# Queries of the later layers kept feature-major and turned by VectorE's block transposes, with attention in another PSUM tensor

**Profile.** The page is one execution under the profiler, slowest core; times in us unless marked ns, Lnnn a source line. Parts: engine busy times, 40 slices in busy tenths (PEclk is TensorE's granted clock), DMA queues, the critical chain, the costliest instruction groups (busy, mean ns, idle before and its releaser), DMA issues.

```text
span 588.1 us, 12233 instructions
## 1 busy us (share of the span) xinstructions
PE 574.6 (98%) x4157; PEld 512.2 (87%) x4157; DVE 488.7 (83%) x831; ACT 434.7 (74%) x764; POOL 326.8 (56%) x396
## 2 busy tenths in 40 slices
PE   7999999999999999999999999999999999999997
PEld 7899888888978989889889898898898898888887
DVE  4887898979878888889889888888898788788675
ACT  2679595875876877868868768768778687687762
POOL 6897145656853863441451542433524767877663
PEclk9999999999999999999999999999999999999999
DMA  8409242323323344445444435445452442432202
GB/s 268 120 12 327 75 161 82 128 91 124 130 86 118 104 130 144 120 132 164 124 136 156 128 127 164 110 154 151 113 164 68 120 148 83 126 130 62 79 37 108
DMA packets 75374, 73.57 MB, mean 125 GB/s; under 512 B 27312, under 2 KB 65584, under 8 KB 75312
## 3 DMA queue, kind: packets, MB, share of 16 engines
q1 hardware_dynamic: 72688, 68.51, 37.1%
q0 software_dynamic: 2048, 4.20, 2.4%
q10 hardware_dynamic: 576, 0.09, 0.1%
HBM read 40.26 MB, written 32.51 MB: 124 GB/s over the span
## 4 chain that ended last, share of the span: by engine, by line
PE 75%; POOL 8%; issue 5%; DVE 4%; DMA 3%; ACT 3%; SPq 1%; another core or an unknown queue 0%; ACTq 0%; DVEq 0%; POOLq 0%
PE psY L538 24%; PE psH L432 6%; PE psT L580 6%; PE psH L433 6%; PE psH L434 6%; PE psS L612 6%; PE psM L592 6%; PE psT L427 5%; PE psT L646 5%; PE psS L481 2%; POOL gate L2130 1%; POOL qsm L2176 1%; DMA turned<-through 1%; POOL gate L2111 1%; POOL rstd L2079 1%
## 5 line engine op out<-in xcount | busy, mean ns | idle before, releaser
L538 PE MATMUL psY<-w_all,hid 128*128 128x128 f32 x1504 | 183.4, 275 | 1.5 <-DVE hid L1599 0.8
L538 PEld LDWEIGHTS psY<-w_all,hid 128*128 128x128 f32 x1504 | 177.0, 192 | 4.9 <-issue 2.3
L1599 DVE TENSOR_TENSOR hid<-psH,hsl 128x512 f32<-128x512 f32 x191 | 126.9, 678 | 17.5 <-ACT hsl L990 16.3
L990 ACT ACTIVATE hsl<-psH 128x512 f32<-128x512 f32 x191 | 108.1, 591 | 36.4 <-PE psH L434 32.7
L2176 POOL TENSOR_TENSOR qsm<-qe,qrec 128x1024 f32<-128x1024 f32 x24 | 46.5, 1938 | 107.9 <-DVE qrec L1675 107.9
L2154 POOL TENSOR_TENSOR xn_lo<-xn,xn_hi 128x512 fp32r<-128x512 f32 x48 | 60.7, 1285 | 66.7 <-ACT xn_hi L1062 65.2
L432 PE MATMUL psH<-xn_hi,w_hi 128*128 128x512 f32 x191 | 85.7, 449 | 1.0 <-DVE hid L1599 1.0
L1028 ACT ACTIVATE xh<-X,shift,rstd 128x128 f32<-128x128 f32 x188 | 77.0, 483 | 7.5 <-POOL shift L2083 7.2
L433 PE MATMUL psH<-xn_hi,w_lo 128*128 128x512 f32 x191 | 75.6, 396 | 0.0
L434 PE MATMUL psH<-xn_lo,w_hi 128*128 128x512 f32 x191 | 75.3, 394 | 0.0
L2079 POOL TENSOR_TENSOR rstd<-veps,minus_half 128x8 f32<-128x8 f32 x44 | 73.3, 1666 | 0.0
(11 more groups left out here) (163 smaller groups left out, 997.5 us busy)
## 6 DMA issues: line engine op xcount, KB each, us to landing
through<-turn SPq DMA_DIRECT2D x22, 512.0 KB
turn<-through SPq DMA_DIRECT2D x88, 128.0 KB
through<-blocks SPq DMA_DIRECT2D x20, 512.0 KB
turned<-through SPq DMA_DIRECT2D x80, 128.0 KB
wb<-expert_rows SPq DMA_DIRECT2D x40, 128.0 KB, 2.0
sorted_x<-blocks SPq DMA_DIRECT2D x5, 512.0 KB, 5.5
xs_xsT<-sorted_x SPq DMA_DIRECT2D x40, 64.0 KB, 2.4
sorted_y<-ys SPq DMA_DIRECT2D x10, 256.0 KB, 2.4
```

The lines of the kernel that those rows point to most:

```text
L538: last = nc.tensor.matmul(tile(psY, t), tile(hid[:, c, :], t), w2_all[:, n // NBATCH, c, :], start=(c == 0 and t == 0), stop=(c == NC - 1) ...
L990: nc.scalar.activation(hsl[:, i % 2, :], psH[:, i % 2, :], ACT.Copy, scale=SLOPE) \
L1599: nc.vector.tensor_tensor(hid[:, i % NC, :], psH[:, i % 2, :], hsl[:, i % 2, :], ALU.max) \
```

**Old kernel.**

| What | Before |
| --- | --- |
| time, median of 3 runs | 590.46 us (589.13 to 591.93) |
| span of the profiled execution (its own time is not listed apart) | 588.1 us |
| busy: TensorE / VectorE / ScalarE / GpSimd | 574.6 / 488.7 / 434.7 / 326.8 us |
| the same, share of the span | 98% / 83% / 74% / 56% |
| granted TensorE clock, mean | 1.000 |

**Reference program.**

```python
def linear_attn(q, k, v):
    q = softmax(q, axis=-1)                     # over the 16 features of a head
    k = softmax(k, axis=-2)                     # over the 1024 tokens
    context = einsum('bhnd,bhne->bhde', k, v)
    return einsum('bhnd,bhde->bhne', q, context)

for i in range(6):
    xn = layernorm(x, ln1_w[i], ln1_b[i])
    q, k, v = (heads(xn @ w[i]) for w in (wq, wk, wv))
    x = unite(linear_attn(q, k, v)) @ wo[i] + bo[i] + x
    xn = layernorm(x, ln2_w[i], ln2_b[i])
    hdn = xn @ w1[i]
    x = where(hdn >= 0, hdn, 0.01 * hdn) @ w2[i] + x
out = x_in + x * silu(expert(layernorm(x_in)) * top_weight)
```

**Change tried.** For items 4 to 23 the queries are computed feature-major in two products of 512 tokens. VectorE turns the 32x32 blocks of the result from PSUM into SBUF, takes the head maxima from there, and GpSimd subtracts them; after exponential, sum and scaling VectorE turns the blocks again into the operand of attention. TensorE's transposes and ScalarE's copy of them are gone for these items. Their attention goes to psM, which also holds the queries, instead of psT. Each round trip of a transposed array through DRAM is split in two steps, and the order of the steps is new on every engine; the core of the diff follows, with the repeated slots of TensorE and VectorE.

```diff
         def attention_bank(n):
-            return bank_pair(psH) if in_front(n) else psT[:, :]
+            if in_front(n):
+                return bank_pair(psH)
+            return psT[:, :] if n < NBATCH else psM[:, :]
 
 
...
-            def feature_major1(n):
+            def put1(n):
 
                 if there(n) and n >= NBATCH:
                     k = turned_before1(n)
                     sp.wait_ge(sig("blocks1_ready"), k + 1)
                     wait(sp, "turned1_ready", 16 * NQ * k)
                     sp.dma_start(through1, blocks1[:, :]).then_inc(sig("through1_ready"), 16)
-                    sp.wait_ge(sig("through1_ready"), 16 * (k + 1))
+
+            def take1(n):
+
+                if there(n) and n >= NBATCH:
+                    sp.wait_ge(sig("through1_ready"), 16 * (turned_before1(n) + 1))
                     wait(sp, "xnT_ready", n)
                     quadrants(turned1, through1, "turned1_ready")
 
...
-            def feature_major2(n):
+            def put2(n):
 
                 if there(n) and 0 < n < ITEMS - 1:
                     k = turned_before2(n)
                     sp.wait_ge(sig("blocks2_ready"), k + 1)
                     wait(sp, "turned2_ready", 16 * NQ * k)
                     sp.dma_start(through2, blocks2).then_inc(sig("through2_ready"), 16)
-                    sp.wait_ge(sig("through2_ready"), 16 * (k + 1))
+
+            def take2(n):
+
...
                     pe.wait_ge(sig("xnT_ready"), n + 1)
-                    if n > 0 and in_front(n - 1):
+                    if n > 0 and (in_front(n - 1) or n > NBATCH):
                         pe.wait_ge(sig("expkT_ready"), n)
                     else:
                         wait(pe, "x1_added", n)
@@ -585,12 +629,21 @@
 
                 if there(n):
                     pe.wait_ge(sig("xnT_ready"), n + 1)
-                    wait(pe, "qe_ready", n)
-                    if n == 3:
-                        pe.wait_ge(sig("place_step"), 2)
-                    for t in range(NT):
-                        last = nc.tensor.matmul(tile(psM, t), tile(xnT, t), wq_all[:, n // NBATCH, :],
-                                                start=True, stop=True)
+                    if in_layer0(n):
+                        wait(pe, "qe_ready", n)
+                        if n == 3:
+                            pe.wait_ge(sig("place_step"), 2)
+                        for t in range(NT):
+                            last = nc.tensor.matmul(tile(psM, t), tile(xnT, t), wq_all[:, n // NBATCH, :],
+                                                    start=True, stop=True)
+                    else:
+                        if n == NBATCH:
+                            pe.wait_ge(sig("qe_ready"), NBATCH)
+                        else:
+                            pe.wait_ge(sig("x1_added"), n)
+                        for h in (0, 1):
+                            last = nc.tensor.matmul(psM[:, h * HALF:(h + 1) * HALF], wq_all[:, n // NBATCH, :],
+                                                    xnT[:, h * HALF:(h + 1) * HALF], start=True, stop=True)
                     last.then_inc(sig("q_done"), 1)
 
...
             def slot(s):
-                attention(s - 2)
-                output(s - 4, 4)
-                output(s - 4, 5)
-                output(s - 4, 6)
-                output(s - 4, 7)
-                if group_of(s) is not None:
-                    apply_expert(group_of(s))
-                hidden(s - 3, 0)
-                hidden(s - 3, 1)
-                keys(s - 1)
-                queries(s - 1)
-                hidden(s - 3, 2)
-                hidden(s - 3, 3)
-                keys_by_token(s - 1)
-                output(s - 3, 0)
-                output(s - 3, 1)
-                key_sums(s - 1)
-                output(s - 3, 2)
-                context(s - 1)
-                hidden(s - 3, 4)
-                hidden(s - 3, 5)
                 mixing(s - 1)
+                if s > 10 and s - 1 < 23:
+                    hidden(s - 3, 5)
                 output(s - 3, 3)
-                queries_by_feature(s - 1)
-                hidden(s - 3, 6)
+                if s > 10 and s - 1 < 23:
+                    hidden(s - 3, 6)
                 hidden(s - 3, 7)
+                if s < 23 and group_of(s + 1) is not None:
+                    apply_expert(group_of(s + 1))
+                if s < 23:
+                    attention(s - 1)
+                if s < 23:
+                    output(s - 3, 4)
+                if s < 23:
+                    output(s - 3, 5)
+                if s < 23:
+                    output(s - 3, 6)
+                if s < 23:
+                    output(s - 3, 7)
+                if s < 23:
+                    hidden(s - 2, 0)
+                if s < 23:
+                    hidden(s - 2, 1)
+                if s < 23:
+                    keys(s)
+                if s < 23:
+                    queries(s)
+                if s < 23:
+                    hidden(s - 2, 2)
+                if s < 23:
+                    keys_by_token(s)
+                if s < 23:
+                    hidden(s - 2, 3)
+                if s < 23:
+                    output(s - 2, 0)
+                if s < 23:
+                    key_sums(s)
+                if s < 23:
+                    hidden(s - 2, 4)
+                if s < 23 and s + 1 > 10:
+                    queries_by_feature(s - 1)
+                if s < 23:
+                    context(s)
+                if s < 23:
+                    output(s - 2, 1)
+                if s < 23:
...
             def exp_queries(n):
 
                 if there(n):
-                    act.wait_ge(sig("qe_ready"), n + 1)
+                    if in_layer0(n):
+                        act.wait_ge(sig("qe_ready"), n + 1)
+                    else:
+                        act.wait_ge(sig("q_lowered"), after_layer0(n) + 1)
                     nc.scalar.activation(qe[:, :], qe[:, :], ACT.Exp).then_inc(sig("expq_ready"), 1)
 
             def queries_by_feature(n):
 
-                if there(n):
+                if there(n) and in_layer0(n):
                     act.wait_ge(sig("tq_done"), n + 1)
                     wait(act, "attn_done", n)
...
+            def turn_queries(n):
+
+                if there(n) and not in_layer0(n):
+                    dve.wait_ge(sig("q_done"), n + 1)
+                    dve.wait_ge(sig("qsm_ready"), n)
+                    nc.vector.transpose(qe[:, :], psM[:, :]).then_inc(sig("q_turned"), 1)
+
             def query_maxima(n):
 
                 if there(n):
-                    dve.wait_ge(sig("q_done"), n + 1)
-                    nc.vector.tensor_reduce(qmax[:, :], by_head(psM[:, :]), AX_X, ALU.max) \
+                    if in_layer0(n):
+                        dve.wait_ge(sig("q_done"), n + 1)
+                        src = psM
+                    else:
+                        dve.wait_ge(sig("q_turned"), after_layer0(n) + 1)
+                        src = qe
+                    nc.vector.tensor_reduce(qmax[:, :], by_head(src[:, :]), AX_X, ALU.max) \
                         .then_inc(sig("qmax_ready"), 1)
-                    dve.wait_ge(sig("qmax_ready"), n + 1)
-                    wait(dve, "qsm_ready", n)
-                    nc.vector.tensor_tensor(by_head(qe[:, :]), by_head(psM[:, :]), over_head(qmax[:, :]),
-                                            ALU.subtract).then_inc(sig("qe_ready"), 1)
+                    if in_layer0(n):
+                        dve.wait_ge(sig("qmax_ready"), n + 1)
+                        wait(dve, "qsm_ready", n)
+                        nc.vector.tensor_tensor(by_head(qe[:, :]), by_head(psM[:, :]), over_head(qmax[:, :]),
+                                                ALU.subtract).then_inc(sig("qe_ready"), 1)
+
+            def queries_by_feature(n):
+
+                if there(n) and not in_layer0(n):
+                    dve.wait_ge(sig("qsm_ready"), n + 1)
+                    dve.wait_ge(sig("attn_done"), n)
+                    nc.vector.transpose(qsmT[:, :], qsm[:, :]).then_inc(sig("qsmT_ready"), 1)
...
             def slot(s):
-                add_y(s - 4, 0)
-                if group_of(s) is not None:
-                    rows_by_feature(group_of(s))
-                statistics1(s, 0)
-                leaky(s - 4, 6)
+                add_attention(s - 2)
                 if s % NBATCH == 3 and s < ITEMS:
                     stage_w1(s // NBATCH)
-                leaky(s - 4, 7)
-                add_attention(s - 2)
                 statistics2(s - 2)
                 add_y(s - 4, 1)
-                if group_of(s) is not None:
-                    expert_bias(group_of(s))
+                statistics1(s, 0)
                 statistics1(s, 1)
-                leaky(s - 3, 0)
-                key_maxima(s - 1)
-                leaky(s - 3, 1)
-                query_maxima(s - 1)
-                blocks_of_norm2(s - 2)
-                leaky(s - 3, 2)
```

(222 more changed lines are left out.)

737 lines of the change are left out of this document (404 added, 333 removed).

**Forecast.** TensorE was taken to bound the stretch changed, busy all 22.96 us of a period: 590.5 us less 18.6 us (20 items of 0.93 us) gives 572, plus about 5 us of waits before attention: 577 us, range 568 to 590.

**Effect.** Change in run time: +1.2%.

The change made the kernel slower: 598.08 us, median of 4 runs (595.08 to 599.23), against 589.8 us before on the same chip. The ratio is 1.012 with a 95% interval of 1.0085 to 1.0155. The profiled execution took 597.63 us, with a span of 595.9 us. The forecast was 577 us.

The account below looks back on a forecast made before the run.

Parts of the forecast that it names:

- What leaves TensorE: Items 4 to 23: eight transposes (0.87 us) go, query products fall from 1.78 to 1.72 us; 0.93 us an item, 18.6 us.
- these near ties: VectorE 98% full, GpSimd 21.3 of 22 us at the scatters, second turning just late: about 5 us of TensorE waits before attention.
- a nearly full VectorE: VectorE goes from 20.36 to about 21.6 us of a 22.03 us period, 98% full, so any late input will show.
- GpSimd's 21.3 us in the stretch of the scatters: In the scatters' stretch GpSimd was to go from 19.34 to 21.3 us of 22, with the added subtraction priced at 1.94 us.
- the 572 us of TensorE's work alone: Whole kernel: 590.5 less 18.6 us taken off TensorE, if nothing else came to bind.
- The other side that the forecast named: VectorE and GpSimd can't keep so full an order: 20 periods each 0.5 us longer, about 600 us; chance of slower 0.14.

**Why the prediction was wrong.**

The forecast was a gain, 577 us for 590.5; measured was a loss, 598.1 us for 589.8.

*What leaves TensorE: right.* The forecast took eight transposes and a little of the query products off TensorE, 0.93 us an item, 18.6 us in all. 400 TensorE instructions are gone, and the steps that replace them have their forecast prices (1.249 and 1.233 us for the turnings, 1.937 us for the subtraction).

*The step that failed: "I expect these near ties to give back about 5 us, as waits of TensorE before attention."* With 18.6 us of work gone and the span 7.8 us longer, TensorE stands 26.4 us more than before, five times the forecast. And it stands little before attention: waits there are shown with 2.7 us in sum, 0.5 us before the change. The rest stands before key transposes, keys, feed-forward chunks and the last output products.

*The main cause, shown in sum:* the steps that went to VectorE and GpSimd in place of TensorE's, together with the length that they add to the chain of the queries. With the ends of the lists mended (the last steps of ScalarE, VectorE and GpSimd put near their order of before), cutting VectorE's second turning and GpSimd's subtraction to 64 of 1024 columns, all waits and orders kept, brought 591.6 to 581.4 us: 10.2 us at full clock in both, the largest part of the 26.4 us that an experiment gave back. On the changed kernel itself both turnings cut gave 6.3 us, and the subtraction cut 7.2 us; some 3 us of each go with a higher granted clock, estimated from the one execution of the change at a like clock.

The forecast took a nearly full VectorE for the danger (21.6 of 22.03 us in a period of the middle), and it set GpSimd's 21.3 us in the stretch of the scatters against 22 us, from which it had not taken the 0.93 us that it gave the other periods; 21.07 us would have been less than the sum. Measured, neither engine is full: VectorE is busy 91% of the middle and 90% of the stretch with the scatters, GpSimd 72% there. Results that come late in fixed orders cost time without a full engine. In the trace the two cut steps are worth 2.5 us in the eleven middle periods and 8.0 us outside them, with GpSimd's scatters and gathers on either side. How much of the 10.2 us is busy time and how much is the longer chain was not separated: cutting a step shortens both.

*What the forecast did not price at all:* the new orders at the end. Putting one silu back behind the last exponentials took 4.65 us off; mending the ends of ScalarE's, VectorE's and GpSimd's lists took 6.5 us off in all (598.1 to 591.6). In the changed kernel one extra pair of table switches let TensorE wait 2.9 us, and the granted clock then stood at its lower level for 6.8 us. The Trainium skill, "ScalarE: Activation LUTs", section "What ACT_TABLE_LOAD costs", gives about 1283 ns for the load, and the trace agrees with 1283 ns each time. It adds a drain of about 1380 ns to each switch; the timeline has 0.02 us on either side of each of these two loads, so here the measurement decides for the load alone.

*The middle:* a period fell from 22.98 to 22.83 us where 22.05 was in reach. With both turnings cut it was 22.64 us, with the subtraction cut 22.59 us, and with the second turning and the subtraction cut together no shorter, 22.60 us. In each of these kernels TensorE stands about 0.3 us at the key transposes: from the start of the product ahead of them to the start of the one behind them 1.4 us pass, 1.1 us in the kernel before. The new list leaves one feed-forward chunk less between the query products and them. Moving them one chunk later removed that wait, and waits of 0.6 us for VectorE's leaky steps took its place: a period of 22.86 us, and a kernel 3.0 us slower, of which about 1 us is left at a like clock. So VectorE's list and TensorE's list hold each other there. Which order would free them was not found, and the remaining 9 us or so between 581.4 us and the 572 us of TensorE's work alone stay open in part.

*The other side that the forecast named,* every one of 20 periods 0.5 us longer and 600 us in all, is near in the time but not in the way: the eleven middle periods became 0.16 us shorter each, and the kernel lost ahead of them (1.6 us), in the next three periods (2.7 us) and at the end (6.3 us).

*That the orders of before would not do* was shown for one placement: the same treatment of the queries, each new step beside the one it belongs to in the orders of before, took 653.7 us.

**What to carry to other kernels.**

Work taken off the engine that bounds comes back only as far as the engines that take it over deliver in time in every stretch. Slack alone is not enough: here GpSimd was busy 72% and VectorE 90% of the stretch with the scatters, and the gain was lost all the same. So follow the longer chain through each stretch, the crowded ones above all, and not only the sums of an average period. When a change carries new instruction lists, read their ends on their own: look for a function of another table ahead of the last exponential, and for a step in the last list positions that waits for another engine. Where two in-order lists feed each other several times a period, moving one step usually moves the wait; compare instruction counts per stretch rather than busy shares to see whether anything was gained. And compare the granted clock of two kernels before a difference is put down to the step that was cut.

**What the runs showed of the hardware.**

Two operations from two operands in SBUF hinder each other across VectorE and GpSimd: VectorE's sum of 128x512 took 2.76 us beside a GpSimd addition of 2.36 us that had just begun. It took 1.19 us with the ends mended, where it met the last 0.6 us of GpSimd's, and 0.69 us in the kernel before, where it began behind GpSimd's. Each time it ended about as if it had begun when GpSimd's was done. The other way round, a GpSimd addition that began 0.17 us behind such an operation of VectorE (582.93 to 584.15 us) took 3.30 us, and 2.38 us with the ends mended, where VectorE ran none such as it began. The Trainium skill, "SBUF — State Buffer", section "SBUF: two separate sides", has such a pair taken by one engine for a whole instruction while the other waits, and the 2.76 us agree with that.

The block transposes cost about the same from PSUM (1.249 us) and from SBUF (1.233 us) for 128x1024; for 128x64 they took 0.249 and 0.234 us.

In the changed kernel a wait of TensorE of 2.9 us was followed by 6.8 us at the lower clock, and likewise with the subtraction cut; with both turnings cut a wait of 2.5 us at the same place was followed by none.
